# The bias of the first FFN product moves from the gelu into a LoRA product, and a gelu covers 512 columns

### What does this kernel compute?

```python
probs = jax.nn.softmax(x @ W_r.T + b_r, axis=-1)
w_topk, idx_topk = jax.lax.top_k(probs, K)            # K = 2 of 8 experts
base1 = x @ W1.T + b1                                 # b1: 2048 values, not zero
u1 = jnp.einsum('nd,erd->ner', x, A1)
for k in range(K):
    oh = jax.nn.one_hot(idx_topk[:, k], E, dtype=x.dtype)
    z1 = (u1 * oh[:, :, None]).reshape(N, E * R)      # E * R = 64
    h = act(base1 + z1 @ B1_rf * SCALING)             # act: tanh gelu
    ...                                               # second product, weighted sum
```

### Which lines change?

The bias b1 no longer goes to the gelu. It is loaded as a row, split into a high and a low float16 part, and put into rows 64 and 96 of the low part of the LoRA weights, `b1w[1]`. Before, that low part held the LoRA weights' rounding errors in all 128 rows (64 for the high and 64 for the low part of z). Now its rows 64 to 127 hold zeros and the two bias rows, and it is multiplied with a new operand `zb`: the high part of z in rows 0 to 63, and ones in rows 64 and 96 for the first expert's product (zeros for the difference). GpSimd prepares the rows before its loop, VectorE copies z into `zb` once per pair, and each gelu is one instruction over 512 columns instead of two over 256. `aT` and `em` share a tile to make room; the two halves of the bias land in `x1` and `uc`, which have guards for it (left out here).

```diff
-        b1s = sb("b1s", [P, FC])
+        zb = sb("zb", [P, 2, T], F16)
+        b1r = [x1[...], uc[...]]                       # two halves of 1024 columns
...
-                    sp.dma_start(b1s[:, :], b1c).then_inc(ld_c.sem, 16)
+                    for h, part in enumerate(b1r):
+                        for row in (R64, R64 + 32):
+                            sp.dma_start(part[row:row + 1, :], b1c[:, h * FF // 2:(h + 1) * FF // 2]).then_inc(ld_b.sem, 16)
                     for j in range(5):
                         weights(j)
...  GpSimd, t == -2, after identh and before everything of its loop
+                    pool.memset(b1w[1][R64:P, :], 0.0).then_inc(c_b1.sem, 1)
+                    pool.wait_ge(c_b1.sem, 1)
+                    pool.memset(zb[R64:P, :, :], 0.0).then_inc(c_b1.sem, 1)
+                    pool.wait_ge(c_b1.sem, 2)
+                    pool.memset(zb[R64:R64 + 1, 0, :], 1.0).then_inc(c_b1.sem, 1)
+                    pool.wait_ge(c_b1.sem, 3)
+                    pool.memset(zb[R64 + 32:R64 + 33, 0, :], 1.0).then_inc(c_b1.sem, 1)
+                    pool.wait_ge(c_b1.sem, 4)
+                    pool.wait_ge(ld_b.sem, 16 * 4)
+                    done = 4
+                    for h, part in enumerate(b1r):
+                        cols = slice(h * FF // 2, (h + 1) * FF // 2)
+                        hi_row, lo_row = slice(R64, R64 + 1), slice(R64 + 32, R64 + 33)
+                        low = gv[0][:, :, :, :].rearrange("p a b c -> p (a b c)")[lo_row, cols]
+                        pool.tensor_scalar(b1w[1][hi_row, cols], part[hi_row, :], WS, None, ALU.mult).then_inc(c_b1.sem, 1)
+                        pool.wait_ge(c_b1.sem, done + 1)
+                        pool.tensor_scalar(low, part[lo_row, :], WS, None, ALU.mult).then_inc(c_b1.sem, 1)
+                        pool.wait_ge(c_b1.sem, done + 2)
+                        pool.tensor_scalar(b1t[lo_row, :], part[lo_row, :], WS, None, ALU.mult).then_inc(c_b1.sem, 1)
+                        pool.wait_ge(c_b1.sem, done + 3)
+                        pool.tensor_tensor(b1w[1][lo_row, cols], b1t[lo_row, :], low, ALU.subtract).then_inc(c_b1.sem, 1)
+                        done += 4
+                        pool.wait_ge(c_b1.sem, done)
...  gelu on ScalarE (base, delta and combine wait for i + 1 instead of 2 * i + 2)
-                for k in range(2):
-                    act.activation(hid[:, int(second), i % 2, k * T:(k + 1) * T], H[i % 2][:, k * T:(k + 1) * T],
-                                   ACT.Gelu_apprx_tanh, bias=b1s[:, 2 * i + k:2 * i + k + 1], scale=1.0 / WS)\
-                        .then_inc(done.sem, 1)
+                act.activation(hid[:, int(second), i % 2, :], H[i % 2][:, :], ACT.Gelu_apprx_tanh, scale=1.0 / WS)\
+                    .then_inc(done.sem, 1)
...  VectorE, i == 0, between router(t, False) and the statistics of pair t + 2
                             router(t, False)
+                            dve.wait_ge(z_s.sem, z_s.at(t, 1))
+                            dve.tensor_copy(zb[0:R64, :, :], zs[0:R64, :, :]).then_inc(z_d.sem, 1)
...  TensorE
-            def lora(n, i, which, done):
+            def term(i, which, a):
                 for k in range(2):
                     f = 2 * i + k
-                    for a in range(2):
-                        last = mm(H[i % 2][:, k * T:(k + 1) * T], b1w[a][:, f * P:(f + 1) * P], zs[:, which, :],
-                                  start=False, stop=(a == 1))
-                last.then_inc(done.sem, 1)
+                    last = mm(H[i % 2][:, k * T:(k + 1) * T], b1w[a][:, f * P:(f + 1) * P], (zs, zb)[a][:, which, :],
+                              start=False, stop=(a == 1))
+                return last
+            def lora(n, i, which, done):
+                term(i, which, 0)
+                term(i, which, 1).then_inc(done.sem, 1)
...
-                            lora(t, 0, 0, base_p)
-                            lora(t, 1, 0, base_p)
+                            for i0 in range(2):
+                                term(i0, 0, 0)
+                            pe.wait_ge(z_d.sem, z_d.at(t, 1))
+                            for i0 in range(2):
+                                term(i0, 0, 1).then_inc(base_p.sem, 1)
```

More of the change, by code:

```diff
@@ L110, in flamingo_kernel @@
         gt = sb("gt", [P, 4, HB])
-        aT = sb("aT", [HB, P])
         MT = sb("MT", [HB, P])
@@ L114, in flamingo_kernel @@
         em = sb("em", [HB, P])
+        aT = em
         emt = sb("emt", [P, HB])
@@ L154, in flamingo_kernel @@
         SB = len(stage)
+        b1r = [x1[:, :, :].rearrange("p a b -> p (a b)"), uc[:, :, :].rearrange("p a b -> p (a b)")]
+        b1t = u[:, :, :].rearrange("p h e -> p (h e)")[:, 0:FF // 2]
         ld_c = cnt("ld_c", 0)
@@ L166, in flamingo_kernel @@
         passed = cnt("passed", 0)
+        ld_b, c_b1 = cnt("ld_b", 0), cnt("c_b1", 0)
         c_pool, c_dve, c_act = cnt("c_pool", 0), cnt("c_dve", 0), cnt("c_act", 0)
@@ L189, in flamingo_kernel @@
         xt_p, xt_h, xt_l = cnt("xt_p", 2), cnt("xt_h", 2), cnt("xt_l", 2)
+        z_d = cnt("z_d", 1)
         ro_p, ro_d, ro_e, z_p, z_s = cnt("ro_p", 1), cnt("ro_d", 23), cnt("ro_e", 1), cnt("z_p", 2), cnt("z_s", 2)
-        base_p, g0_a, del_p, g1_a = cnt("base_p", NS), cnt("g0_a", 2 * NS), cnt("del_p", NS), cnt("g1_a", 2 * NS)
+        base_p, g0_a, del_p, g1_a = cnt("base_p", NS), cnt("g0_a", NS), cnt("del_p", NS), cnt("g1_a", NS)
         v_d_, g_d_, hi_a, lo_d = cnt("v_d", NS), cnt("g_d", NS), cnt("hi_a", 2 * NS), cnt("lo_d", 2 * NS)
@@ L201, in flamingo_kernel @@
         block = ctx.enter_context(nc.Block())
-        NCONST = 9
+        NCONST = 8
         jobs = []
@@ L354, in body @@
                     pool.tensor_copy(identh[:, :], ident[:, :]).then_inc(c_pool.sem, 1)
+                    pool.wait_ge(c_pool.sem, 11 + NE)
+                    pool.memset(b1w[1][R64:P, :], 0.0).then_inc(c_b1.sem, 1)
[21 more added lines that the diff above has]
+                        pool.wait_ge(c_b1.sem, done)
                 if ok(m):
@@ L419, in gelu @@
                         act.wait_ge(lo_d.sem, lo_d.at(prior[0], 2 * prior[1] + 2))
-                for k in range(2):
-                    act.activation(hid[:, int(second), i % 2, k * T:(k + 1) * T], H[i % 2][:, k * T:(k + 1) * T],
-                                   ACT.Gelu_apprx_tanh, bias=b1s[:, 2 * i + k:2 * i + k + 1], scale=1.0 / WS)\
-                        .then_inc(done.sem, 1)
+                act.activation(hid[:, int(second), i % 2, :], H[i % 2][:, :], ACT.Gelu_apprx_tanh, scale=1.0 / WS)\
+                    .then_inc(done.sem, 1)
             def evacuate(m, g):
                 act.wait_ge(av_p.sem, av_p.at(m, g + 1))
+                if isinstance(m, int) and m == 0 and g == 0:
+                    act.wait_ge(c_b1.sem, 12)
                 if g % 2 == 0 and past(m - 1):
@@ L579, in combine @@
                 h0, h1 = hid[:, 0, i % 2, :], hid[:, 1, i % 2, :]
-                dve.wait_ge(g1_a.sem, g1_a.at(n, 2 * i + 2))
+                dve.wait_ge(g1_a.sem, g1_a.at(n, i + 1))
                 if i == 0:
@@ L622, in center @@
                     dve.wait_ge(xt_p.sem, xt_p.at(m - 1, 2))
+                if isinstance(m, int) and m == 0 and b == 0:
+                    dve.wait_ge(c_b1.sem, 12)
                 stt(uc[:, b, :].rearrange("p (h e) -> p h e", e=DH), st[:, 3, hs].unsqueeze(2).to_broadcast([P, NH, DH]),
@@ L700, in weights @@
                 done = sum(parts[:j])
+                rows = slice(0, R64 if j == len(jobs) - 1 else P)
                 for i, (c0, c1_, s, dst) in enumerate(jobs[j][1]):
                     dve.wait_ge(w_hi.sem, done + i + 1)
-                    stt(dst[1], staged(j, c0, c1_, dst), s, dst[0], ALU.mult, ALU.subtract).then_inc(w_lo.sem, 1)
+                    stt(dst[1][rows], staged(j, c0, c1_, dst)[rows], s, dst[0][rows], ALU.mult, ALU.subtract)\
+                        .then_inc(w_lo.sem, 1)
             def body(t):
@@ L863, in base @@
                 if past(prior[0]):
-                    pe.wait_ge(g1_a.sem, g1_a.at(prior[0], 2 * prior[1] + 2))
+                    pe.wait_ge(g1_a.sem, g1_a.at(prior[0], prior[1] + 1))
                 for k in range(2):
@@ L870, in base @@
                                start=(k == 0 and c == 0 and a == 0 and b == 0))
-            def lora(n, i, which, done):
+            def term(i, which, a):
                 for k in range(2):
                     f = 2 * i + k
-                    for a in range(2):
-                        last = mm(H[i % 2][:, k * T:(k + 1) * T], b1w[a][:, f * P:(f + 1) * P], zs[:, which, :],
-                                  start=False, stop=(a == 1))
-                last.then_inc(done.sem, 1)
+                    last = mm(H[i % 2][:, k * T:(k + 1) * T], b1w[a][:, f * P:(f + 1) * P], (zs, zb)[a][:, which, :],
[4 more added lines that the diff above has]
+                term(i, which, 1).then_inc(done.sem, 1)
             def delta(n, i):
```

(9 more changed lines are left out.)

### What does the profiler show before the change?

One profiled execution on the slowest core, in us unless ns is written; L12 is line 12 of the kernel. 1 busy time (PEld: TensorE's weight loads), 2 busy tenths in 40 slices (PEclk: granted clock), 3 DMA queues, 4 the chain that ended last, 5 costly groups with the idle time before them and its releaser, 6 DMA issues.

```text
span 1281.3 us, 33034 instructions
## 1 busy us (share of the span) xinstructions
PE 1110.1 (87%) x12496; PEld 814.2 (64%) x12496; DVE 1019.9 (80%) x1986; ACT 819.3 (64%) x1816; POOL 363.5 (28%) x263
## 2 busy tenths in 40 slices
PE   2149999999898999999899998989899999989997
PEld 1036766666676666667666666766666676666764
DVE  4596978789797878979788897978789797877854
ACT  2647676666757666676766667666665767666442
POOL 3143322312332241233224123322412333230300
PEclk9999999999999999999999999999999999999999
DMA  7812030301203031020303002030300203020000
GB/s 254 271 54 84 19 133 18 116 33 42 89 16 131 16 115 33 36 95 16 131 16 115 33 32 99 16 131 16 115 33 29 103 16 131 0 83 18 1 18 17
DMA packets 38165, 87.41 MB, mean 68 GB/s; under 512 B 5744, under 2 KB 14576, under 8 KB 33392
## 3 DMA queue, kind: packets, MB, share of 16 engines
q1 hardware_dynamic: 38128, 86.91, 19.0%
HBM read 78.25 MB, written 8.65 MB: 68 GB/s over the span
## 4 chain that ended last, share of the span: by engine, by line
ACT 29%; DVE 29%; PE 16%; issue 14%; DMA 9%; POOL 1%; DVEq 1%; SPq 1%; ACTq 0%; POOLq 0%
ACT decay L464 10%; PE hid L858 7%; ACT hid L421 6%; DMA decay<-mscr 5%; PE y L858 5%; ACT gv_h L443 4%; DVE hid L586 4%; DVE hid L584 4%; DVE gv_l L591 2%; ACT C_h L475 2%; DMA mscr<-MT 2%; DVE Ct L603 2%; DVE x L645 2%; DVE uc L641 2%; DVE st L630 2%
## 5 line engine op out<-in xcount | busy, mean ns | idle before, releaser
L858 PE MATMUL hid<-xT_h,w_h 128*128 128x256 f16 x1024 | 280.2, 274 | 18.4 <-ACT hid L421 16.6
L858 PE MATMUL hid<-xT_l,w_h 128*128 128x256 f16 x1024 | 279.8, 273 | 0.0
L858 PE MATMUL hid<-xT_h,w_l 128*128 128x256 f16 x1024 | 279.8, 273 | 0.0
L421 ACT ACTIVATE hid<-hid,b1s 128x256 f32<-128x256 f32 x512 | 207.1, 474 | 69.6 <-PE hid L858 43.8
L858 PE MATMUL y<-w_h,gv_l 128*128 128x512 f16 x512 | 194.6, 380 | 0.0
L858 PE MATMUL y<-w_l,gv_h 128*128 128x512 f16 x512 | 194.0, 379 | 0.0
L858 PE MATMUL y<-w_h,gv_h 128*128 128x512 f16 x512 | 194.0, 379 | 0.0
L858 PE MATMUL u_lora<-a,gv_h 128*128 128x128 f16 x1024 | 163.5, 220 | 35.0 <-DVE gv_l L588 21.6
L441 ACT ACTIVATE gv_h<-hid 128x512 f16<-128x512 f32 x128 | 80.3, 627 | 169.3 <-DVE hid L584 169.2
L464 ACT ACTIVATE decay<-decay,acol 128x128 f32<-128x128 f32 x512 | 154.5, 387 | 34.6 <-DMA decay<-mscr 34.4
L858 PE MATMUL u_lora<-a,gv_l 128*128 128x64 f16 x1024 | 161.1, 193 | 0.0
(11 more groups left out here) (187 smaller groups left out, 2632.3 us busy)
## 6 DMA issues: line engine op xcount, KB each, us to landing
decay<-mscr SPq DMA_DIRECT2D x32, 1024.0 KB, 5.6
xin<-in_x SPq DMA_DIRECT2D x16, 512.0 KB, 3.5
kin<-in_ctx_T SPq DMA_DIRECT2D x16, 512.0 KB, 8.5
vin<-in_ctx_tok SPq DMA_DIRECT2D x16, 512.0 KB, 3.4
xres<-in_x SPq DMA_DIRECT2D x16, 512.0 KB, 7.5
out<-xoo SPq DMA_DIRECT2D x16, 512.0 KB, 2.8
hid<-in_w1t SPq DMA_DIRECT2D x2, 1024.0 KB, 6.0
xoo<-in_w2t SPq DMA_DIRECT2D x2, 1024.0 KB, 7.1
```

The source lines that it names most:

```text
L421: act.activation(hid[:, int(second), i % 2, k * T:(k + 1) * T], H[i % 2][:, k * T:(k + 1) * T], ACT.Gelu_apprx_tanh, bias=b1s[:, 2 * i + k ...
L858: return pe.matmul(out_, l, r, start=start, stop=stop, skip_group_check=True)
```

### How long did it take before?

| | |
|---|---|
| median of three runs | 1282.55 us (1280.14 to 1287.09) |
| profiled execution, its own time | 1283.17 us |
| its span, from first to last instruction | 1281.3 us |
| granted TensorE clock | 0.998 of full speed |
| PE busy | 1110.1 us (87%), 12496 matmuls |
| DVE busy | 1019.9 us (80%) |
| ACT busy | 819.3 us (64%); L421, the gelus: 207.1 us, 512 of 474 ns |
| POOL busy | 363.5 us (28%) |
| one period of the loop (from one start of the decays to the next) | 619.93 to 694.62 us, 74.7 us |

### What was predicted before the run?

The prediction took TensorE as nearly the bound in the loop, busy 87% of the span. From 1282.5 us, -12 us in the loop and +12 us at the start gave 1282.5, put at 1283 us, range 1272 to 1296.

### What happened to the run time?

Run time went up by 1.7%.

The changed kernel takes 1304.62 us (median of four runs, 1302.47 to 1309.25) against 1283.36 us before: 1.0169 times the time, 95% interval 1.0136 to 1.0203. It is 21.3 us slower. The profiled execution took 1302.47 us, its span is 1300.8 us, and the mean granted clock is 0.988 of full speed, against 0.998 before.

A forecast was written before the change was run, and what follows sets the result against it.

The forecast's parts named there:

- That the start passes the delay on: Start: rv near 24 us instead of 6, gate products near 30 instead of 16.55, little absorbed: +12 us, between 8 and 14.
- The price of the operations at the start: GpSimd before its first rv: eight dependent operations over 1024 columns, six at 1.04 us and two at 2.18, 10.6 us.
- The gain of the gelu: Loop, ScalarE: about 0.27 us saved per gelu, only those ahead of TensorE waits counting; net 0.8 us per period, -12 us.
- The copy of z: Loop, VectorE: its new wait for zs and its copy take about 0.3 us off the gelu gain per period.
- The rival to a slower kernel: Gelu saving mostly ends in other waits, loop gains only 3 us, start costs 14: 1294 us; chance of slower 0.32.

### Why was the prediction wrong?

The prediction was 1283 us, with a range of 1272 to 1296: one gelu over 512 columns instead of two over 256 gains 12 us in the loop, GpSimd's preparation of the bias rows costs 12 us at the start. The kernel took 1304.62 us, 21.3 us more than the 1283.36 us before.

The main cause is two costs that are larger than the gain. GpSimd prepares the bias rows ahead of everything else and so holds up the whole start, which costs 25 us: with this work moved into a later gap of GpSimd the time fell from 1304.62 to 1279.59 us. The new copy of z, with VectorE's wait before it and TensorE's wait behind it, costs 21.8 us: the kernel before with nothing but the gelu over 512 columns without bias took 1256.94 us, and 1278.69 us with the copy and the waits added. That takes back most of the 26 us that this gelu brings. -26 + 22 + 25 is +21 us.

- **That the start passes the delay on: right in words, not in its figures.** The prediction said that rv (the first result of GpSimd at the start), the weight conversions and the weight loads hang together and that little is absorbed. rv came 27.5 us late, the first gate product 27.1 us, and the first pair entered the loop 26.1 us late. The prediction had rv 18 us late, but the gate products at 30 us, 13.5 us late, and took 12 us into its sum: it let some 6 us disappear without a reason, and the trace shows 1.4 us absorbed on the whole way.
- **The price of the operations at the start: the first failed step.** "I price six at 1.04 us and two at 2.18: 10.6 us." The six multiplications by a scalar were priced with a row of a copy. A multiplication took 2.77 us, the subtraction 2.12, so the eight took 21.5 us with the gaps. With copies in place of the multiplications each took 1.03 us and the whole kernel 9.0 us less. That one partition is no cheaper than 128 was right: 2.12 us for 1 row against 2.18 for 128.
- **The gain of the gelu: the second mis-sized term.** The prediction gave it 0.27 us per gelu; measured were 0.24 (207.1 against 145.3 us busy over 256 gelus). But it took this for a saving of the merging, by comparing gelus that have a bias with copies that have none. Two gelus of 256 columns without the bias are busy 161.5 us: three quarters of the saving come with the dropped bias operand, and in the changed kernel going back to two gelus cost only 4.8 us. That the size fits is luck. Then it let only 0.8 us per period through, since "only those ahead of a wait of TensorE count". With nothing else changed the gelu over 512 columns without bias shortened the period from 74.9 to 73.1 us and the kernel by 26 us. TensorE's direct wait for a gelu fell by 0.9 us, half of the 1.8; where the other half was won was not followed up.
- **The copy of z: the third failed step, and the costliest part of it was not seen.** The prediction gave VectorE's wait and copy 0.3 us per period. The copy lasts 0.28 us only where GpSimd is idle. Otherwise it ended just after GpSimd's subtraction of 2.05 us and took 0.49 to 1.44 us, TensorE waited 0.5 us for it per period, and the full-clock period was 73.7 instead of 73.1 us. In eight of the 15 periods the clock of TensorE also fell to half for about 3.4 us right after. Seven of these are periods of full length and took 75.2 us on average, 1.5 us more again; the last, shorter one took 1.9 us more than without the copy. From the first pair to the last the changed kernel needed 1107.8 us, and the kernel with only the new gelu 1087.6: 20.2 us, near the 21.8 us that the copy and its waits cost by themselves.
- **The rival to a slower kernel**, 1294 us, had the right direction for both parts (a small gain of the loop, a larger cost of the start) and too small a start; its small gain had another cause, not gelus that end in other waits but the copy. The lower clock was in no rival.

It was first thought that the denser work of TensorE brought the half clock. The densest kernel, with only the new gelu, ran at 0.998 of full speed and had no such stretch in the loop, and the changed kernel with two gelus of 256 columns, less dense, kept eight. What remains open is how the copy brings the half clock, and why only in some periods: TensorE's pause at the copy is longer in all of them.

### What carries over to other kernels?

Work put on an idle engine is free only in its gaps. Before the loop every engine's first result may carry the start: the same block of GpSimd, 25 us of work, cost 25 us in front of its first result and under 1 us in a later gap (1257.71 us with the block there and no copy of z, against 1256.94 without the block). Price an operation by a row of the same operation on the same engine and with the same operands: a copy is not a multiplication, and a gelu with a bias is not one without. When a small copy is put between two engines at the place where TensorE already pauses, look up what GpSimd does there if the copy is VectorE's, and look at the granted clock by stretches afterwards: the mean of 0.988 hardly shows the eight stretches, which cost some 12 us (an estimate: eight times 1.5 us).

### What did the runs show of the hardware?

- GpSimd took 2.77 us to multiply 1024 float32 values of one partition by a constant, and 1.03 us to copy them. A subtraction took 2.12 us for one partition and 2.18 us for 128.
- A float16 copy of 64 x 512 on VectorE took 0.28 us alone and, in the changed kernel, 0.49 to 1.44 us beside a subtraction of GpSimd, and always ended about 0.15 us after it.
- The granted clock fell to half for about 3.4 us in the middle of a loop in which TensorE is busy 93% of the period (68.5 of 73.5 us), each time 1.3 to 3.0 us after the start of the same operation of ScalarE, the evacuation of z. It fell in seven to ten periods of 15 in all five kernels here that have the copy, and in none of the three without it.
- A gelu over 256 columns has a median of 473 ns with the bias operand and 384 ns without it; one over 512 columns without it has a median of 597 ns.
